# Per-channel softmax edge pass: the gather adds to the attributes in SBUF in place of a second matmul

### What is the reference?

```python
def _L2_gnn_ref(node_feats, edge_feats, mlp_w, mlp_b, src, dst):
    m = jax.nn.relu(node_feats[src] + edge_feats) + EPS        # (50000, 128)
    logits = m * BETA
    seg_max = jax.ops.segment_max(logits, dst, num_segments=n)
    ex = jnp.exp(logits - seg_max[dst])
    denom = jax.ops.segment_sum(ex, dst, num_segments=n)
    a = ex / denom[dst]
    agg = jax.ops.segment_sum(m * a, dst, num_segments=n)
    ...
x = _layernorm(x + _L0_gnn_ref(...), axis=-1)                  # edge pass e0
x = _layernorm(x + _L1_gnn_ref(...), axis=-1)                  # edge pass e1
x = _layernorm(x + _L2_gnn_ref(x, edge_attr_128, ...), axis=-1) # edge pass e2
x = _layernorm(x + _L3_gnn_ref(...), axis=-1)                  # edge passes e3, e4
```

### Which lines change?

In e2 the attributes of a group are loaded into `rows_in`, the gather of e2 waits for that load and adds to what is there, and TensorE only transposes. The other passes keep their gathers as they were.

```diff
@@ edges_sync, kind "soft" @@
                     sp.sem_inc(gate_sp, 1)
-                    sp.dma_start(ea[:, r, :].rearrange("p (c d) -> p c d", c=CH),
+                    sp.dma_start(rows_in[:, r, :, 0:D],
                                  t["ea128"][bass.ds(g * GE, GE), :].rearrange("(c p) d -> p c d", p=P)).then_inc(
                         here, 16)
@@ edges_gpsimd @@
                 pool.wait_ge(SEM[e, "idx_here"], g + 1)
+                if e == "e2":
+                    pool.wait_ge(SEM[e, "loads_here", x.r], 16 * LOADS_OF["soft"] * (x.v + 1))
                 pool.sem_inc(gate_pool, 1)
                 for j in range(CH):
-                    pool.indirect_dma_start(rows_in[:, x.r, j, 0:k], None, table_d[e], bass.IndirectOffsetOnAxis(
-                        ap=idx[:, x.r, j:j + 1], axis=0)).then_inc(SEM[e, "rows_here", x.r], 16)
+                    rows, index = rows_in[:, x.r, j, 0:k], bass.IndirectOffsetOnAxis(ap=idx[:, x.r, j:j + 1], axis=0)
+                    if e == "e2":
+                        op = pool.indirect_dma_start(rows, None, table_d[e], index, compute_op=ALU.add)
+                    else:
+                        op = pool.indirect_dma_start(rows, None, table_d[e], index)
+                    op.then_inc(SEM[e, "rows_here", x.r], 16)
@@ edges_tensor, sources @@
                 V = bank(V_BANK + s)
-                if kind == "sum":
-                    for j in range(CH):
-                        mm = pe.transpose(V[:, j * P:(j + 1) * P], rows_in[:, x.r, j, 0:D], w("ident"))
-                else:
-                    pe.wait_ge(SEM[e, "loads_here", x.r], 16 * LOADS_OF[kind] * (x.v + 1))
-                    for j in range(CH):
-                        o = V[:, j * P:(j + 1) * P]
-                        pe.matmul(o, rows_in[:, x.r, j, 0:D], w("ident"), start=True, stop=False, is_transpose=True)
-                        mm = pe.matmul(o, ea[:, x.r, j * P:(j + 1) * P], w("ident"), start=False, stop=True)
+                for j in range(CH):
+                    mm = pe.transpose(V[:, j * P:(j + 1) * P], rows_in[:, x.r, j, 0:D], w("ident"))
                 mm.then_inc(SEM[e, "expanded"], 1)
```

### What did one profiled run look like?

One profiled execution on the slowest core, in us unless ns is written; L12 is line 12 of the kernel. 1 busy time (PEld: TensorE's weight loads), 2 busy tenths in 40 slices (PEclk: granted clock), 3 DMA queues, 4 the chain that ended last, 5 costly groups with the idle time before them and its releaser, 6 DMA issues. The chain is left out here.

```text
span 3740.4 us, 64268 instructions
## 1 busy us (share of the span) xinstructions
PE 2341.4 (63%) x14265; PEld 1908.3 (51%) x14265; DVE 2785.0 (74%) x4350; ACT 1624.6 (43%) x3227; POOL 2392.1 (64%) x2164
## 2 busy tenths in 40 slices
PE   2443336699999956665555464666666346666663
PEld 2333324566666633555555354666665346666653
DVE  4444444389999954699999646999999369999993
ACT  1111103255555533455555423555555135555551
POOL 6777751467777750577777517777775377777752
PEclk9999998689999978777777767999999679999996
DMA  7555550367878740476667507887776268788861
GB/s 240 127 128 127 126 111 12 115 188 225 226 214 225 218 121 1 135 200 194 195 198 200 154 28 198 207 208 210 208 206 182 61 186 209 209 206 209 209 173 42
DMA packets 668323, 620.13 MB, mean 166 GB/s; under 512 B 75730, under 2 KB 574994, under 8 KB 667738
## 3 DMA queue, kind: packets, MB, share of 16 engines
q1 hardware_dynamic: 312986, 225.80, 24.5%
q0 software_dynamic: 88336, 220.66, 21.5%
q10 hardware_dynamic: 266928, 172.84, 15.0%
HBM read 436.19 MB, written 183.01 MB: 166 GB/s over the span
## 5 line engine op out<-in xcount | busy, mean ns | idle before, releaser
L469 POOL DMA_INDIRECT rows_in<-e_table,idx x1568 | 1809.3, 1154 | 760.5 <-issue 516.9
L1008 ACT ACTIVATE clip<-xd 128x512 f32<-128x512 f32 x784 | 486.2, 620 | 209.9 <-DVE xd L906 208.3
L1031 ACT ACTIVATE rows_out<-PS 128x512 f32<-128x512 f32 x490 | 290.6, 593 | 626.3 <-PE PS L640 605.3
L925 DVE TENSOR_TENSOR_SCAN den<-rw,den,pw 128x512 f32<-128x512 f32 x388 | 496.5, 1280 | 3.2 <-PE PS L640 3.2
L600 PE MATMUL PS<-W,rows_in 128*128 128x128 f32 x784 | 241.8, 308 | 406.8 <-DVE one_hot L851 216.3
L925 DVE TENSOR_TENSOR_SCAN num<-rw,num,pv 128x512 f32<-128x512 f32 x388 | 489.1, 1261 | 0.0
L469 POOL DMA_INDIRECT rows_in<-in_x,idx x392 | 391.0, 997 | 132.5 <-issue 113.1
L640 PE MATMUL PS<-W,num 128*128 128x128 f32 x1960 | 372.9, 323 | 34.0 <-ACT rows_out L1031 16.3
L900 DVE TENSOR_TENSOR_SCAN U<-score,U,marks_b 128x512 f32<-128x512 f32 x291 | 371.9, 1278 | 0.0
L995 ACT ACTIVATE qx<-PS 128x512 f32<-128x512 f32 x196 | 117.7, 600 | 562.0 <-PE PS L601 547.4
L600 PEld LDWEIGHTS PS<-W,rows_in 128*128 128x128 f32 x784 | 120.7, 154 | 452.2 <-DVE one_hot L851 319.5
(11 more groups left out here) (244 smaller groups left out, 4749.0 us busy)
## 6 DMA issues: line engine op xcount, KB each, us to landing
marks_b<-marks_d SPq DMA_DIRECT2D x294, 256.0 KB
win<-e_window SPq DMA_DIRECT2D x1176, 64.0 KB
e_out<-rows_out ACTq DMA_DIRECT2D x196, 268.0 KB
e_out<-rows_out ACTq DMA_DIRECT2D x98, 512.0 KB
e_out<-rows_out ACTq DMA_DIRECT2D x98, 272.0 KB
e_out<-rows_out ACTq DMA_DIRECT2D x98, 256.0 KB, 2.6
rows_in<-e_table,idx POOLq DMA_INDIRECT x1568
A<-in_ea SPq DMA_DIRECT2D x98, 256.0 KB, 4.8
```

Source lines behind the costliest of these rows:

```text
L469: pool.indirect_dma_start(rows_in[:, x.r, j, 0:k], None, table_d[e], bass.IndirectOffsetOnAxis(ap=idx[:, x.r, j:j + 1], axis=0)).then_inc( ...
L925: nc.vector.tensor_tensor_scan(out[:, s, :], rw[:, s, :], x, init, ALU.mult, ALU.add).then_inc(SEM[e, n], 1)
L1008: nc.scalar.activation(clip[:, n, :], xd[:, s, :], ACT.Relu, scale=sign).then_inc(SEM[e, "clipped"], 1)
L1031: nc.scalar.activation(rows_out[:, s, :, 0:D], bank(b).rearrange("p (c d) -> p c d", d=D), ACT.Copy).then_inc(SEM[e, "evac"], 1)
```

### What were the times without the change?

| what | value |
|---|---|
| median of 3 runs | 3747.5 us |
| profiled execution, span | 3740.4 us |
| e2, first to last transposition (line 559) | 1535.9 to 2111.6 us |
| VectorE busy, 1850 to 1950 us | 95.04 us of 100 |
| GpSimd busy, 1850 to 1950 us | 79.32 us of 100 |
| TensorE busy, 1850 to 1950 us | 56.47 us of 100 |
| ScalarE busy, 1850 to 1950 us | 58.03 us of 100 |
| DMA engines' busy share, same stretch | 0.69, at 197 GB/s |
| attribute load of e2, issue to landing | 4.7 us |

### Faster or slower?

Slower: a run takes 5.7% more time than it did.

The changed kernel takes 3969.3 us (median, 3955.81 to 3981.47) against 3747.95 us for the kernel before in the same comparison, so it is slower by 221 us: the ratio is 1.0569, with a 95% interval from 1.0518 to 1.0619. Its profiled execution, the fastest of its four, has a span of 3954.0 us, 213.6 more than the profiled one before.

What follows compares the result with a forecast made beforehand. The prediction took GpSimd and VectorE as level bounds in e2 at 5.97 us a group. Dearer gathers add 0.24 x 4 x 98 = 94 us: 3747.5 + 94 = about 3840 us, range 3742 to 4010 us.

Steps and rivals of the forecast that it cites:

- e2: The per-channel softmax pass, one of five edge passes, its transposes running from 1536 to 2112 us, where the change acts.
- the price: Each accumulating gather in e2 takes GpSimd 0.2 to 0.3 us longer: 0.24 x 4 x 98 = 94 us.
- the bound: In e2 GpSimd's gathers and gaps fill the stretch, 4 x (1.19 + 0.30) = 5.97 us a group, level with VectorE.
- What the removed matmuls are worth: TensorE's added matmuls in e2, about 194 us in 98 groups, bring next to nothing when removed, as TensorE is no bound.
- Waiting for the load: In e2 the gather must wait for the attribute load, landing 4.7 us after issue; that wait should be hidden.
- The ring of about 24 us: Buffers for four groups in e2, about 24 us, claimed to hide the 4.7 us attribute load.
- two rows of plain gathers: Profile rows, 0.997 us in the first pass and 1.191 in e2, whose difference was about the extra assumed per gather.
- an extra operand: In e2 each gathered row also reads its destination, claimed to make the gather 0.2 to 0.3 us longer.
- The other side: In e2 issue costs nothing more, load hidden, VectorE keeps 5.97 us: about 3747 us; chance of within 0.2%: 0.32.

### Why was the prediction wrong in the price and right in the bound?

**The main cause.** The accumulating form of the indirect DMA occupies GpSimd longer than the plain form, and in this pass, the per-channel softmax pass, GpSimd had no time to spare. The mean gather went from 1.191 to 1.720 us. There are four in a group and 98 groups: 4 x 0.529 x 98 = 207 us. The pass itself, by the starts of VectorE's first and last message (a message is its first instruction of a group), went from 576.0 us (1538.8 to 2114.8) to 786.2 us (1547.3 to 2333.5), which is 210 more. With the addition put alone into the old kernel, second matmul and separate buffer kept, the time was 3943.25 us against 3743.15. With the addition alone taken out of the new one it was 3754.84 us, a ratio of 1.0027 (0.9992 to 1.0063). So the addition by itself makes 200 us of the loss of 221, in a single run, and its absence undoes the loss as far as these times can tell.

**Who sets the period: right.** The prediction read that GpSimd's gathers and the gaps between them fill the stretch completely, 4 x (1.19 + 0.30) = 5.97 us a group, level with VectorE. Wherever gathers added, GpSimd was the one that never waited beyond its gaps and VectorE the one that did: with the change it stood idle for 101.4 us of 400 in front of its messages. The sum of the gathers and gaps gave 8.08 us a group with the change (8.1 measured over the pass, 786.2 / 97), 7.17 with two of the four gathers adding (7.2), and 7.15 with two of four adding and 64 rows in each gather (7.1). That agreement only restates that GpSimd was without a pause.

**A part that neither the prediction nor the shortest times give.** A gather is at times stretched. The shortest plain gathers and their gaps make only 4 x (0.94 + 0.30) = 4.96 us a group, so about 1 us of the 5.97 before was stretch. With the change the shortest ones make 4 x (1.54 + 0.30) = 7.36 us and the stretches 0.7. Without any stretch the period would have gone from VectorE's 5.97 us to 7.36, an estimate of 98 x 1.39 = 136 us; the pass lost 210. The stretches were there in every variant, 0.6 to 1.25 us a group, and what causes them stays open.

**What the removed matmuls are worth: right.** They were said to bring next to nothing. The new kernel without the addition, which lacks these matmuls too, is not faster than the old one, and the old kernel with the addition, which keeps them, takes 8.05 us a group as the new one does. TensorE's mean granted clock in the pass fell from 0.78 to about 0.57 of 2.4 GHz, nearer its 1.2 GHz level, in the new kernel without the addition, as in the changed kernel, and without the addition the period stayed at the old 5.97 us. So neither the work nor the clock of TensorE set the period.

**Waiting for the load: right in the period.** The ring of about 24 us was said to hide the load of 4.7 us. In the new kernel GpSimd never waits over 0.3 us for it in the steady stretch. Only the start of the pass shows it: VectorE's first message comes at 1547.3 us instead of 1538.8, and at 1547.2 in the new kernel with a plain gather, while it comes at 1537.1 in the old kernel with the addition, where nothing waits for the load. These 8.5 us were not in the prediction's sum; with the 210 of the pass they make 219, where the whole profiled execution was 213.6 us longer. The 8.5 us are seen in the traces; in the times of the new kernel with a plain gather they can't be told from no change.

**The step that failed: the price of the adding form.** The prediction took 0.2 to 0.3 us more for a gather, and 0.24 for its sum, as about the difference between two rows of plain gathers, 0.997 us in one pass and 1.191 in another (0.194). That gave 94 us and 3840 us in all. The term measured 0.529 us, over twice as much, and the time was 3969.3 us. That it still lay inside the range from 3742 to 4010 is owed to the range's width. The two rows had been the wrong measure. Their difference comes from stretches of single gathers; the shortest plain gather is 0.94 us in either pass, as the line of the first pass (whole run) and that of the softmax pass (1536 to 2112 us) show, both of the kernel before:

```profile
L469 POOL DMA_INDIRECT rows_in<-in_x,idx x392: 942/947/4973, 4.4 to 522.9; - x196
```

```profile
L469 POOL DMA_INDIRECT rows_in<-e_table,idx x385: 941/949/1853, 1535.8 to 2106.5; - x193
```

The adding form raises this floor itself, to 1.54 us. A mean that varies with the surroundings says nothing about what another form of the instruction costs.

**Why the form is dearer.** The prediction gave as its reason that each row's destination must be read too, as an extra operand. The runs don't bear this out as the price. It is not the data: with 256 bytes a row in place of 512 the median stayed at 1.545 us. It is not a backlog of earlier additions: the first one of the pass took 1.58 us. It is mostly not the number of rows, nor the packets that come with them: with 64 rows in place of 128 the shortest was 1.43 us, still 0.51 over the plain one, though the packets of a gather, plain and adding ones together, fell from 87 to 56. What GpSimd does in the extra 0.5 to 0.6 us, no trace shows, so this much of the cause stays open. The Trainium skill, in "Perfetto Trace Analysis", section "DMA Instruction — SWDGE (GPSIMD)", says that the profiler ends such an instruction when the last descriptor is generated, not when the data has moved. By that rule, the time is preparation and not transfer, and the traces agree: an instruction of 1.55 us lands 3.9 us after its issue (both medians), and halving its bytes leaves its length as it was.

**The other side, as the prediction put it.** For the case in which the issue costs nothing more, the load is hidden and VectorE keeps the period, it gave 3747 us. What took that case away is the issue alone: the other two conditions hold in the new kernel with a plain gather, at 5.97 us a group and 3754.84 us.

### What carries over to other kernels?

Before you move an operation into a DMA that GpSimd issues, look at whether GpSimd's instructions and the gaps between them already fill the stretch: a busy share of 80% was a full engine here, since each gather has 0.30 us in front of it. Price the new form of the instruction by a run with that form alone, not by the spread of the old form's means. Its floor (its shortest and median) is a first measure, but the stretches above it have to be added: here 0.6 to 1.25 us a group. And work taken off an engine that waits for others (TensorE at 56% busy) bought nothing here.

### What did the runs show of the hardware that was not expected?

- An indirect DMA that adds takes GpSimd 1.54 us at the least, a plain one 0.94, each over 128 rows of 512 bytes. Halving the bytes changed the median of the adding one by 1 ns; halving the rows took 0.02 us off the shortest plain one and 0.11 off the shortest adding one.
- An adding gather moves in 144 packets where a plain one of the same rows moves in 32. With 256 bytes a row it is still 145. The kernel with two of each kind per group has 14626 packets for 168 gathers, 87 each, near the mean of the two (88). With 64 rows in each of the two kinds it is 56.
- Both forms are stretched at times, in the steady part of the pass the plain one to 1.85 us and the adding one to 2.38. With two kinds in a group the stretches moved to the adding ones (1.995 us on the mean, against 0.990). What causes them stays open.
